# Graph layer with segment sums by one-hot matmul: the one-hot moved to the weight side in two column halves, and indices kept in a ring

## The diff under test

The operands of the segment matmul swap sides: the one-hot, now W = 64 wide, is the weight, and the messages move. Even j write partitions 0 to 63 of `psT`, odd j partitions 64 to 127. ScalarE copies the two half sums to SBUF, and one more matmul against `fold` (two stacked 64 by 64 identities) adds the halves and turns them back to feature by node. On TensorE the transposes of the next group move behind the first dense and the second counting block. The index arrays shrink from 202 groups to a ring of 24, and the range of the relative indices is reduced for each piece of 8 groups; the final check reduces these 26 values.

```diff
-W = 40
+W = 64
+IDR = 3
-        src_all = sb("src_all", [P, G, J], I32)
-        dst_all = sb("dst_all", [P, G, J], I32)
+        src_all = sb("src_all", [P, IDR * IDX, J], I32)
+        dst_all = sb("dst_all", [P, IDR * IDX, J], I32)
+        ranges = sb("ranges", [P, 2, -(-G // IDX)])
+        half_sums = [sb(f"half_sums{b}", [P, D]) for b in range(2)]
+        fold = sb("fold", [P, W])
...
+        def place(g):
+            return g % (IDR * IDX)
...
+            def halves(g):                      # ScalarE
+                act.wait_ge(s_seg, g + 1)
+                if g >= 2:
+                    act.wait_ge(s_tot, g - 1)
+                nc.scalar.copy(half_sums[g % 2][:, :], psT[:, 0:D]).then_inc(s_half, 1)
...
+                if 1 <= g <= G:
+                    halves(g - 1)
                 some(0)
                 if g + 1 < G:
                     attributes(g + 1, 0)
...
             def relative(k):                    # VectorE, once in 8 steps
...
+                dve.wait_ge(e_rel, k + 1)
+                flat = rel[:, r, :].rearrange("p g j -> p (g j)")
+                nc.vector.tensor_reduce(ranges[:, 0, k:k + 1], flat, axis=AX, op=ALU.max).then_inc(f_rng, 1)
+                nc.vector.tensor_reduce(ranges[:, 1, k:k + 1], flat, axis=AX, op=ALU.min).then_inc(f_rng, 1)
...
+            nc.vector.tensor_add(fold[:, :], ident[:, 0:W], ident[:, P - W:P]).then_inc(s_fold, 1)
...
             def checks():
-                nc.vector.tensor_reduce(viol[:, 0:1], rel[:, :, :].rearrange("p g j -> p (g j)"), axis=AX,
-                                        op=ALU.max).then_inc(f_chk, 1)
-                nc.vector.tensor_reduce(viol[:, 1:2], rel[:, :, :].rearrange("p g j -> p (g j)"), axis=AX,
-                                        op=ALU.min).then_inc(f_chk, 1)
+                nc.vector.tensor_reduce(viol[:, 0:1], ranges[:, 0, :], axis=AX, op=ALU.max).then_inc(f_chk, 1)
+                nc.vector.tensor_reduce(viol[:, 1:2], ranges[:, 1, :], axis=AX, op=ALU.min).then_inc(f_chk, 1)
...
             def sums(g, base):
-                dve.wait_ge(s_seg, g + 1)
+                dve.wait_ge(s_tot, g + 1)
...
                 for j in range(J):              # TensorE, segments(g)
                     if j % JH == 0:
                         pe.wait_ge(s_msg, 2 * g + j // JH + 1)
-                    ins = nc.tensor.matmul(psA[:, 0:W], xg[g % XB][:, j, :], hot[g % 2][:, j, :], start=j == 0, stop=j == J - 1)
+                    q = W * (j % 2)
+                    ins = nc.tensor.matmul(psT[q:q + W, 0:D], hot[g % 2][:, j, :], xg[g % XB][:, j, :], start=j < 2,
+                                           stop=j >= J - 2, skip_group_check=True)
                 ins.then_inc(s_seg, 1)
+
+            def total(g):
+                pe.wait_ge(s_half, g + 1)
+                if g == 0:
+                    pe.wait_ge(s_fold, 1)
+                nc.tensor.matmul(psA[:, 0:W], half_sums[g % 2][:, :], fold[:, :], start=True, stop=True).then_inc(s_tot, 1)
...
                 counts_(0)
+                if 1 <= g <= G:
+                    total(g - 1)
+                denses(0)
+                counts_(1)
                 if g + 1 < G:
                     transposes(g + 1, 0)
                 for c, k in plan.due.get((g, 0), []):
                     stage(0, c, k)
-                counts_(1)
-                denses(0)
+                counts_(2)
+                denses(1)
                 if g + 1 < G:
                     transposes(g + 1, 1)
                     project(g + 1, 0)
                 for c, k in plan.due.get((g, 1), []):
                     stage(0, c, k)
-                counts_(2)
-                denses(1)
+                counts_(3)
                 if g + 1 < G:
                     project(g + 1, 1)
-                counts_(3)
                 for c, k in plan.due.get((g, 2), []):
                     stage(0, c, k)
                 denses(2)
```

More of the change, by code:

```diff
@@ L377, in program @@
         s_seg = sem("s_seg")
+        s_half = sem("s_half")
+        s_tot = sem("s_tot")
+        s_fold = sem("s_fold")
         s_acc = sem("s_acc")
@@ L402, in program @@
         f_chk = sem("f_chk")
+        f_rng = sem("f_rng")
         f_chkp = sem("f_chkp")
@@ L516, in indices @@
                 a, b = k * IDX, min((k + 1) * IDX, G - 1)
-                sp.dma_start(src_all[:, a:b, :],
+                at = place(a)
+                sp.dma_start(src_all[:, at:at + b - a, :],
                              src[a * GE:b * GE].rearrange("(g p j) -> p g j", p=P, j=J)).then_inc(d_src[k % 2], 16)
-                sp.dma_start(dst_all[:, a:b, :],
+                sp.dma_start(dst_all[:, at:at + b - a, :],
                              dst[a * GE:b * GE].rearrange("(g p j) -> p g j", p=P, j=J)).then_inc(d_dst[k % 2], 16)
                 if k == NCH - 1:
-                    sp.dma_start(src_all[:, G - 1, :], edges(src, E - GE)).then_inc(d_src[k % 2], 16)
-                    sp.dma_start(dst_all[:, G - 1, :], edges(dst, E - GE)).then_inc(d_dst[k % 2], 16)
+                    last = place(G - 1)
+                    sp.dma_start(src_all[:, last, :], edges(src, E - GE)).then_inc(d_src[k % 2], 16)
+                    sp.dma_start(dst_all[:, last, :], edges(dst, E - GE)).then_inc(d_dst[k % 2], 16)
             def attributes(g):
@@ L692, in group @@
                     pool.wait_ge(s_seg, g - XB + 1)
-                gather(x if g < NX else xb_dram, src_all[:, g, :], xg[g % XB], s_xg[g % XB])
+                gather(x if g < NX else xb_dram, src_all[:, place(g), :], xg[g % XB], s_xg[g % XB])
             def constants():
@@ L949, in relative @@
                 dve.wait_ge(d_dst[k % 2], arrived(k))
-                nc.vector.tensor_tensor(rel[:, a:b, :], dst_all[:, a:b, :],
+                r = slice(place(a), place(a) + b - a)
+                nc.vector.tensor_tensor(rel[:, r, :], dst_all[:, r, :],
                                         base_bc[:, a:b].unsqueeze(2).broadcast_to([P, b - a, J]),
                                         ALU.subtract).then_inc(e_rel, 1)
+                dve.wait_ge(e_rel, k + 1)
+                flat = rel[:, r, :].rearrange("p g j -> p (g j)")
+                nc.vector.tensor_reduce(ranges[:, 0, k:k + 1], flat, axis=AX, op=ALU.max).then_inc(f_rng, 1)
+                nc.vector.tensor_reduce(ranges[:, 1, k:k + 1], flat, axis=AX, op=ALU.min).then_inc(f_rng, 1)
             dve.wait_ge(s_ioc, 3)
             nc.vector.tensor_copy(tab_w, iota_w[:, :]).then_inc(e_tab, 1)
+            nc.vector.tensor_add(fold[:, :], ident[:, 0:W], ident[:, P - W:P]).then_inc(s_fold, 1)
             def shift():
@@ L973, in one_hot @@
                     dve.wait_ge(s_seg, g - 1)
-                where = rel[:, g, :]
+                where = rel[:, place(g), :]
                 if g == G - 1:
@@ L1293, in _ @@
                 if g == G - 4:
-                    dve.wait_ge(e_rel, NCH)
+                    dve.wait_ge(f_rng, 2 * NCH)
                     marks[0] = checks()
```

## The program it belongs to

```python
# first layer
msg  = relu(x[src] + edge_attr @ We.T + be)
aggr = segment_sum(msg, dst, num_segments=N)
h = (1.0 + eps) * x + aggr
h = relu(batchnorm(h @ W1.T + b1))
h = layernorm_affine(h @ W2.T + b2)
x = layernorm(x + relu(h + x))
# second layer
aggr = segment_sum(x[src] @ W, dst, num_segments=N)
out  = layernorm(x + aggr + x @ W_self)
```

## The kernel as it stood

| what | value |
|---|---|
| median of 3 runs | 2227.5 us (2227.31 to 2227.76) |
| profiled execution, its own time | 2223.57 us |
| span in the profile | 2221.7 us |
| TensorE matmul busy | 1842.4 us (83%) |
| TensorE weight load busy | 1515.2 us (68%) |
| VectorE busy | 1190.1 us (54%) |
| ScalarE busy | 909.9 us (41%) |
| GpSimd busy | 1561.5 us (70%) |
| mean granted TensorE clock | 0.919 |

### One profiled run, no edit

The page is one execution under the profiler, slowest core; times in us unless marked ns, Lnnn a source line. Parts: engine busy times, 40 slices in busy tenths (PEclk is TensorE's granted clock), DMA queues, the critical chain, the costliest instruction groups (busy, mean ns, idle before and its releaser), DMA issues. The chain is left out here.

```text
span 2221.7 us, 37400 instructions
## 1 busy us (share of the span) xinstructions
PE 1842.4 (83%) x13947; PEld 1515.2 (68%) x13947; DVE 1190.1 (54%) x1841; ACT 909.9 (41%) x1881; POOL 1561.5 (70%) x1642
## 2 busy tenths in 40 slices
PE   5587877887877888887798899898899998788685
PEld 4577767767776767777687677777677766666543
DVE  6565655755655655655665655665665622312425
ACT  2254444544544445444444444454444422222203
POOL 6777777777777777777777777777777777766300
PEclk9788888898898999998999999999999999899898
DMA  7555555555465556565566667566586765566356
GB/s 218 169 155 158 163 159 168 168 159 182 145 185 186 172 169 216 176 189 160 162 210 198 190 195 242 188 208 215 172 236 216 225 181 156 155 172 178 98 126 159
DMA packets 356442, 398.70 MB, mean 179 GB/s; under 512 B 126142, under 2 KB 290490, under 8 KB 355618
## 3 DMA queue, kind: packets, MB, share of 16 engines
q1 hardware_dynamic: 287586, 208.46, 31.8%
q0 software_dynamic: 52544, 108.57, 18.1%
q10 hardware_dynamic: 16128, 79.21, 9.3%
HBM read 306.54 MB, written 89.55 MB: 178 GB/s over the span
## 5 line engine op out<-in xcount | busy, mean ns | idle before, releaser
L683 POOL DMA_INDIRECT xg<-x_plus_be,src_all x1568 | 1494.5, 953 | 506.4 <-issue 470.5
L791 ACT CAST cb_r<-psC 128x392 f16<-128x392 f32 x784 | 370.1, 488 | 576.5 <-PE psC L1462 560.2
L1414 PE MATMUL psM<-WeT,eaT 128*128 128x128 f32 x3232 | 489.6, 301 | 113.5 <-DVE xg L1134 111.6
L1414 PEld LDWEIGHTS psM<-WeT,eaT 128*128 128x128 f32 x3232 | 455.1, 215 | 144.6 <-issue 130.5
L1526 PE MATMUL psD<-pn,parts_r 128*128 128x512 f16 (+1 forms) x1884 | 468.7, 388 | 74.4 <-DVE acc L1168 63.4
L1462 PE MATMUL psC<-lr 128*128 128x196 f16 x3136 | 399.2, 258 | 22.0 <-DVE lr L1154 22.0
L767 ACT COPY eaT<-psT 128x512 f32<-128x512 f32 x404 | 235.7, 583 | 440.4 <-PE psT L1404 439.2
L1425 PEld LDWEIGHTS psT<-hot,xg 128*128 128x128 f32 x3232 | 388.9, 194 | 15.2 <-issue 3.8
L1134 DVE TENSOR_TENSOR xg<-psM,xg 128x512 f32<-128x512 f32 x404 | 259.3, 683 | 235.6 <-DMA xg<-x_plus_be,src_all 235.4
L1425 PE MATMUL psT<-hot,xg 128*128 128x40 f32 x3232 | 385.5, 280 | 0.0
L1404 PE MATMUL psT<-ident,ea 128*128 128x128 f32 x1616 | 274.1, 296 | 125.3 <-DVE acc L1121 72.3
(11 more groups left out here) (157 smaller groups left out, 555.5 us busy)
## 6 DMA issues: line engine op xcount, KB each, us to landing
ea<-in_edge_attr SPq DMA_DIRECT2D x202, 512.0 KB
counts<-cb_r ACTq DMA_DIRECT2D x98, 784.0 KB
pn<-counts SPq DMA_DIRECT2D x132, 512.0 KB
xg<-x_plus_be,src_all POOLq DMA_INDIRECT x1568
pn<-counts SPq DMA_DIRECT2D x12, 384.0 KB
pn<-counts SPq DMA_DIRECT2D x35, 128.0 KB
pn<-in_x SPq DMA_DIRECT2D x2, 1536.0 KB, 15.2
x_plus_be<-pn SPq DMA_DIRECT2D x2, 1536.0 KB
```

Source lines behind the costliest of these rows:

```text
L683: pool.indirect_dma_start(rows_[:, j, :], None, table, bass.IndirectOffsetOnAxis(ap=index[:, j:j + 1], axis=0)).then_inc(signal, 16)
L791: nc.scalar.copy(to, psC[q % 2][:, 0:2 * KEYS].rearrange("p (b t d) -> p b t d", b=2, d=BD)).then_inc(c_ev, 1)
L1414: ins = nc.tensor.matmul(psM[h][:, j * D:(j + 1) * D], eaT[h][:, j, :], WeT[:, :], start=True, stop=True)
```

## On the chip

Run time went up by 2.6%.

| | before | after |
|---|---|---|
| median | 2227.4 us | 2283.6 us (2281.3 to 2288.6) |
| ratio to before | | 1.0258, 95% interval 1.0239 to 1.0278 |
| profiled execution, its own time | 2223.57 us | 2281.26 us |
| span in the profile | 2221.7 us | 2279.5 us |
| TensorE matmul busy | 1842.4 us | 1790.7 us |

The kernel became 2.6% slower, 56 us. TensorE works 51.7 us less and idles 109.5 us more. By the time of the last gather 52.0 of the span's 57.8 us are lost. The first fence holds lines of the page after, part 5; they answer to the earlier trace rows and, for the other TensorE lines, to the groups of the page before that the text names.

What follows compares the result with a forecast made beforehand. The prediction took GpSimd's issue of row gathers to bound most of the kernel. Its terms, -8 us of waits, -3 us for the check and +2 us of latency, gave -9 us from 2227.5: 2218 us, range 2204 to 2233 us.

Steps and rivals of the forecast that it cites:

- GpSimd's issue of gathers bounds most of the kernel: GpSimd's 1,616 row gathers, 0.95 us each with about 0.3 us between, set the pace: some 10 us a step.
- The two column halves overlap, and TensorE gains 0.5 us a step: In the segment matmuls: 1.91 us a step falls to about 1.1, fold adds 0.3; taken as likelier than no overlap.
- TensorE's gain returns 8 us of GpSimd's waits in the last 40 steps, where TensorE is near full: In the last 40 or so steps, 8 us of the remaining 22.6 us of waits come back from TensorE's saved time.
- The smaller check returns 3 us, out of a wait of 6.8 us behind it: Behind the final check: its two reductions of 1.83 us become 26 wide and return 3 us of a 6.8 us wait.
- The 1 us of latency is hidden by the dense and counting blocks put in between: Segment sums' longer way through ScalarE and a second matmul is hidden except in the last three steps, near 2 us.
- If it is slower, then because the halves do not overlap: 2237 us: In the segment matmuls: TensorE loses 0.3 us in each of 40 full steps, +12 us; slower at all given 0.19.

## Looking back

### Why the prediction was wrong

The prediction was 2218 us in a range of 2204 to 2233; the kernel took 2283.6 us, 1.0258 times the time before (1.0239 to 1.0278).

**The main cause: TensorE's new order of blocks put the first dense block directly behind the fold matmul, and that block waits for VectorE.** A dense block that opens a new run in the bank psD needs VectorE to have added the last run to `acc`. VectorE's program has, in this order, the add of the segment sum to `acc`, two adds to the gathered rows (1.28 us), and then the add of psD's run (0.68 us). Before, TensorE did transposes and counting in that time. After, it idled 151.5 us before psD in place of 74.4, with the transposes of the next group held up behind it; segment sums came later and GpSimd, whose gathers wait for them, stood 95.8 us in place of 35.8. The new order alone, on the kernel before, cost 69 us (2295.1 us, ratio 1.0308 to the kernel before, whose median beside it was 2225.9 us), and with TensorE's old order and all else of the change the loss was gone (2227.4 us, ratio 1.0008). The change with only this block put back behind the transposes took 2224.7 us, as long as before (ratio 0.9999, 0.9986 to 1.0011). The change with only VectorE's add of psD put first took 2186.9 us, and the kernel before with that same move took 2189.3 us with the new order and 2190.8 us with the old. So the order costs by this wait, and no other cost of it shows.

Point by point:

- *GpSimd's issue of gathers bounds most of the kernel.* Right. In the three kernels where VectorE's add of psD comes first, GpSimd waits for segment sums only 8 to 10 us in all and the last gather starts at 2063 to 2065 us, be the segment matmuls 1.1 or 1.9 us a step.
- *The two column halves overlap, and TensorE gains 0.5 us a step.* Right as to the halves: 1.13 us a step for 1.91, estimated 1.1. The fold took 0.42 us where 0.3 was put, so the gain was 0.36 us a step, less 0.1 us of idle before the fold. The Trainium skill, TensorEngine Tiling (Array Packing), Key Properties, says that "Different tiles can execute LdWeights and Matmul in parallel"; this trace agrees: 16 records of 128 moving columns took 1.09 us in 64-column halves, where 8 records over all 128 columns took 1.06 us.
- *TensorE's gain returns 8 us of GpSimd's waits in the last 40 steps, where TensorE is near full.* Wrong, in the cause as well as the size. With TensorE's old order and all else of the change the time was 2227.4 us, ratio 1.0008 (0.9998 to 1.0018), and GpSimd waited 49.1 us for segment sums against 35.8. These waits hung on the add of psD and not on how full TensorE was: in the kernel before with only that add put first, the segment matmuls cost as much as ever (387.5 us) and GpSimd waited 0.9 us between 1600 and 2100 us, against 28.7. Where the matmuls' gain went is open. With the old order TensorE waited 142.5 us ahead of the transposes for the add to `acc`, against 72.3 us before, by the longer way of the sum (ScalarE, fold, VectorE); but with only the first dense block put back that wait was 70.4 us, and the kernel was no faster either.
- *The smaller check returns 3 us, out of a wait of 6.8 us behind it.* Wrong: a misreading. The two reductions fell from 1.83 to 0.17 us each, and with TensorE's old order the wait in that place was still 6.13 us. In the kernel before GpSimd stood from 2077.6 us, 2 us before the check began at 2079.64. What came first was once more a dense block that waited, for 5.08 us, for VectorE's add of psD:

```profile
2073.26 3.98 PE L1526 MATMUL psD<-pn,parts_r 128*128 128x512 f16 x9 [5.08 <-DVE acc L1168]
...
2076.67 0.94 POOL L683 DMA_INDIRECT xg<-x_plus_be,src_all  x1 [0.30 <-issue]
...
2082.22 1.88 PE L1425 MATMUL psT<-hot,xg 128*128 128x40 f32 x16
```

- *The 1 us of latency is hidden by the dense and counting blocks put in between.* This is the step that failed, and it carries the whole loss: it was put at 2 us, and the order cost 56 us (2283.6 us with it, 2227.4 us without). The counting block is filler. The dense block was taken for filler without asking what it waits for; the page before already had the answer: in it, 63.4 us of TensorE's idle time before psD were ended by VectorE's add of psD. A block with a wait of its own on the late engine does not hide that engine's lateness, it passes it on to everything behind it.
- *If it is slower, then because the halves do not overlap: 2237 us.* The kernel was slower, but for another reason: the halves overlapped, and the loss came by the order.

The wait of the counting blocks for ScalarE is new too (59.2 us; before, they waited 22.0 us, all for VectorE) and looked like a second cause. It is not: it stayed at 58.7 us in the kernel that took 2186.9 us.

Of the 57.8 us that the profiled execution lost, 5.8 lie behind the last gather (134.4 us against 128.6). They too go with the order: 142.7 us lie behind it with the new order alone on the kernel before, and 127.4 us with the old order and all else of the change. Through which wait they come was not followed. Open too is whether the cheaper segment matmuls are worth anything once the add of psD is first: 2186.9 us with them and 2189.3 us without, in the same order of blocks, have ratios whose intervals overlap (0.9801 to 0.9834, 0.9819 to 0.9856).

### What to carry to other kernels

Before a block is moved up to fill a wait, list what the block itself waits for: if the releaser sits on the same late engine, behind the very work that is waited for, it is no filler. Look also at the order on that engine: to run a 0.68 us add ahead of three others, with no other change, made the kernel 1.5% faster here. And where another engine's steady issue sets the pace, as here, saved busy time on TensorE did not show; look at the waits that interrupt the pace, and at what each wait began with: a wait that began before an instruction started is not that instruction's.

### What the runs showed of the hardware that was not expected

In this kernel a long wait of TensorE cost a second time. In the timeline of the kernel after, TensorE was busy 2.00 of the 6 us from 1268 us and 0.59 of the 7 us from 1274 us. In the second stretch and when it started again its granted clock was 0.50, the lower of its two levels (1.2 GHz): six dense matmuls took 2.74 us where six take 1.46 us a few microseconds later. The kernel before had the same low clock in this place, after a wait of 5.32 us, but its dense block, behind transposes and counting, took 1.95 us. Over the whole run the 1884 dense matmuls were busy 488.1 us for 468.7, and 449.4 us in the changed kernel with VectorE's add of psD first. The windows view of the kernel after, by stretch (span; busy and count of PE, PEld, DVE, ACT, POOL; granted clock; DMA share; GB/s):

```profile
1268.00:1274.00 6.00, 2.00 (x24) 1.71 (x23) 5.93 (x13) 1.61 (x4) 4.48 (x6) 0.93 0.69 245
1274.00:1281.00 7.00, 0.59 (x4) 0.40 (x2) 4.06 (x7) 0.63 (x2) 5.29 (x6) 0.50 0.22 58
1281.00:1285.00 4.00, 3.54 (x13) 1.82 (x14) 1.00 (x2) 0.00 (x0) 2.83 (x3) 0.50 0.20 49
1286.00:1296.00 10.00, 8.07 (x68) 5.84 (x68) 3.70 (x4) 5.35 (x12) 0.00 (x0) 0.96 0.52 179
```

VectorE also stood 2.90 us (2.69 before, 2.40 in the changed kernel with its add of psD first) just ahead of the add to `acc` with no releaser in the trace, at a step in which it loads eight run-time offsets into registers. It falls on the same late path; that the loads are what takes the time was not tested.
